# Routing of a mixture-of-experts block in an audio tower, one block of shared-expert pieces sooner in the order of VectorE, ScalarE and TensorE

## The chip, the cores and the metric

The kernel runs on one core of one Trainium2 chip. The metric is device time in microseconds (us) of one launch, from start to end of the program on that core; less is better.

## The reference, cut to what matters

A tokeniser, an attention layer and a feed-forward layer follow one another, each on 2944 tokens (128 sequences of 23) of 512 features. The change is in the third, a mixture of 8 experts with a choice of 2 for each token, beside one shared expert that all tokens pass:

```python
xf = x.reshape(T, dim)
scores = jax.nn.softmax((xf @ gate_w).astype(jnp.float32), axis=-1)
_, sel = jax.lax.top_k(scores + expert_bias[None, :], TOPK)
top_scores = jnp.take_along_axis(scores, sel, axis=1)
flat_sel = sel.reshape(-1)
counts = jnp.bincount(flat_sel, length=E).astype(jnp.int32)
order = jnp.argsort(flat_sel, stable=True)
token_idx = order // TOPK
routed_in = xf[token_idx] * top_scores_sorted[:, None]
h = jax.nn.silu(jax.lax.ragged_dot(routed_in, w1, counts)) * jax.lax.ragged_dot(routed_in, w3, counts)
routed_out = jax.lax.ragged_dot(h, w2, counts)
out = jax.nn.silu(xf @ sw1) * (xf @ sw3) @ sw2
out = out.at[token_idx].add(routed_out)
```

## The kernel before, in words

The order of the work is written out by hand: each engine has its own program, and semaphores join them. Within one engine everything runs in program order, so a wait holds up all that stands behind it.

**Shared expert.** The tokens are cut into 8 windows of 368, each of 3 tiles (128, 128 and 112 tokens). A window has 4 pieces m of the hidden width (three of 128 columns and one of 64) and 3 down groups j, one for each tile. For a piece, TensorE does `gate_and_up` (24 matmuls in line 1629, 12 for the last piece), ScalarE a Silu (line 1537), VectorE the product `hidden` (1708), ScalarE its high part (1544), VectorE its low part (1714). The first down group then needs the low parts of all four pieces (TensorE's wait at line 1645 is for piece 3), and VectorE adds each group's result to `h_sb` (1721); the groups use two banks of `y_ps` in turn, so the third needs the first addition done. Windows 0 to 3 run in `shared_steps`, interleaved with the normalisation, transposition and gate matmuls of the 24 tiles (step i of unit u; the last unit, u = 4, has window 3 beside the last four gate results, which `logits` receives in line 1729). Windows 4 to 7 follow without that company.

**Routing.** All on VectorE in `on_vector`, 24 tiles by 8 experts in one instruction each, every step waiting for the one before (`then`). In order: softmax (1803 to 1808, with ScalarE's Exp in line 1588, which needs another function table than Silu), bias (1810), two choices (1820 to 1827), the counts (1829 to 1832), the weights for the payload (1836, 1837); then TensorE's 25 small matmuls for the ranks and totals (`count_ranks`, lines 1688 to 1695); then VectorE's first block of each expert (1842 to 1851), the slot of each choice (1852 to 1857) and each block's expert (1861 to 1865). These stand between the additions of window 3 and the pieces of window 4. `count_ranks` stands after the first down group of window 4.

**From slots to experts.** GpSimd (`on_gpsimd`) waits for `slots_ready` to reach 4: one for each choice's slots, one for the experts' list, one for the step after it. It then issues 48 indirect DMAs (line 1507), two for each tile, which write token and weight of each choice to a `table` in HBM. When all have landed it reads the first block's 256 entries (2016), gathers those rows (2028), and VectorE scales them (2217); TensorE turns them (2167) and starts the block's gate and up products (2155). 30 such blocks follow, each with its expert's weights, which SyncE loads and ScalarE and VectorE split into high and low parts (2083 to 2094, 2207, 2208). Before the first scaling VectorE has the last additions of window 7 and the low parts of the first two weight chunks in its order.

**SyncE** stores the rows of `h` behind each addition (1430), and loads the first expert's weights once the list is there and tile 21 is reached (line 1426 waits for `slots_ready` 3).

Of the kernel before, what the change touches and what calls it, by code (L numbers as in the profile page):

```python
# [5 lines left out]
ALU = mybir.AluOpType  # L6
# [1201 lines left out]
def route_and_share(nc, sems, gate_w, bias, sw1, sw2, sw3, ident, h_sb, normed_t, rows, table, slots, expert_of, out, h_stored,  # L1208
                    attention):

    with ExitStack() as ctx:
# [221 lines left out]
        def on_gpsimd(pool):  # L1433
# [69 lines left out]
            pool.wait_ge(slots_ready, 4)  # L1503
# [9 lines left out]
        def scalar_steps(act):  # L1513
# [163 lines left out]
        def on_tensor(pe):  # L1677
# [19 lines left out]
            for v in range(SHARED, WIN):  # L1697
                for m in range(MC):
                    gate_and_up(v, m)
                for j in range(TPW):  # L1700
                    down(v, j)
                    if v == SHARED and j == 0:
                        count_ranks()

        def vector_steps(dve):
# [17 lines left out]
            def step(u, i, v):  # L1723
                m = i - 1
                piece = v is not None and 0 <= m < MC
                if at := back(u, i, LOGITS):
# [4 lines left out]
                        .then_inc(logits_ready, 1)  # L1731
                if v is not None and i == 0 and not (known(v) and v == 0):
# [47 lines left out]
        def on_vector(dve, first_expert):  # L1780
            step, multiply, hidden_low, add = vector_steps(dve)
            dve.wait_ge(*attention["h_added"])
            shared_steps(dve, step)


            dve.wait_ge(logits_ready, TILES)
            dve.wait_ge(consts_in, 32)
            dve.wait_ge(consts, 14 + EXPERTS + LIMITS + BLOCKS)
# [14 lines left out]
            then(dve.tensor_reduce(best[:], logits[:], AX.X, ALU.max))  # L1803
            dve.tensor_tensor(work[:], logits[:], over_experts(best[:]), ALU.subtract).then_inc(centred, 1)
            dve.wait_ge(exp_done, 1)
            then(dve.tensor_reduce(best[:], scores[:], AX.X, ALU.add))
            then(dve.reciprocal(slot_f[:], best[:]))
            then(dve.tensor_tensor(scores[:], scores[:], over_experts(slot_f[:]), ALU.mult))

            then(dve.tensor_tensor(work[:], scores[:], over_tiles(bias_row[:]), ALU.add))  # L1810
            add(SHARED - 1, 1)
            add(SHARED - 1, 2)

            def hidden_parts(v, m):
                multiply(v, m)
                hidden_low(v, m)

            for k in range(2):
                hidden_parts(SHARED, k)
# [7 lines left out]
                then(dve.tensor_tensor(chosen[k][:], chosen[k][:], over_experts(valid[:]), ALU.mult))  # L1827
            hidden_parts(SHARED, 2)
            then(dve.tensor_tensor(key[:], chosen[0][:], chosen[1][:], ALU.add))
            dve.tensor_copy(both[:], key[:]).then_inc(counts_ready, 1)  # L1830
            then(dve.tensor_reduce(counts[:], key[:].rearrange("p t e -> p e t"), AX.X, ALU.add))
            dve.tensor_copy(per_row[:], counts[:]).then_inc(counts_ready, 1)
            hidden_parts(SHARED, 3)
            for k in range(2):

                then(dve.tensor_tensor(work[:], chosen[k][:], scores[:], ALU.mult))
                then(dve.tensor_reduce(payload[:, :, k, 1].bitcast(F32), work[:], AX.X, ALU.add))

            add(SHARED, 0)
            dve.wait_ge(ranks_done, 1)  # L1840
            dve.wait_ge(counts_done, 1)
            then(dve.tensor_copy(counts[:], counts_ps))
            wide = [P, EXPERTS, LIMITS]
            then(dve.tensor_tensor(over[:], counts[:].unsqueeze(2).broadcast_to(wide),
                                   limits[:].unsqueeze(1).broadcast_to(wide), ALU.is_gt))
            then(dve.tensor_reduce(blocks[:], over[:], AX.X, ALU.add))
            then(dve.tensor_copy(upto[:], blocks[:]))
            for n in range(1, EXPERTS):
                then(dve.tensor_tensor(upto[:, n:n + 1], upto[:, n - 1:n], blocks[:, n:n + 1], ALU.add))
            then(dve.tensor_tensor(start[:], upto[:], blocks[:], ALU.subtract))  # L1850
            then(dve.tensor_scalar(start[:], start[:], float(SLOTS), None, ALU.mult))
            then(dve.tensor_tensor(rank[:], ranks_ps,
                                   over_tiles(start[:]), ALU.add))
            for k in range(2):
                then(dve.tensor_tensor(work[:], chosen[k][:], rank[:], ALU.mult))
                then(dve.tensor_reduce(slot_f[:], work[:], AX.X, ALU.add))
                dve.tensor_copy(slots[:, k, :], slot_f[:]).then_inc(slots_ready, 1)
                dve.wait_ge(slots_ready, k + 1)

            wide = [P, BLOCKS, EXPERTS]  # L1860
            then(dve.tensor_tensor(passed[:], block_no[:].unsqueeze(2).broadcast_to(wide),
# [489 lines left out]
```

## Time and profile before

| | us |
|---|---|
| three runs, median (lowest to highest) | 1881.25 (1879.27 to 1882.05) |
| the profiled execution, its own time | 1881.21 |
| its span, first to last instruction | 1879.7 |
| TensorE busy | 1788.1 (95%) |
| VectorE busy | 1305.3 (69%) |
| ScalarE busy | 1027.5 (55%) |
| GpSimd busy | 568.4 (30%) |

The mean granted clock of TensorE was 0.978 of full speed. The busy shares are averages over four stages with different limits: tokeniser, attention, shared expert with routing, experts. The change touches only the third, which in the trace ends at about 1366 us, and what follows directly from it. There the timeline of each engine and the chain of waits tell more than the shares. The 1.5 us between span and time of the execution lie outside the instructions.

### The profile page before, as it was taken

What the parts mean: (1) busy time and instruction counts of PE and PEld (TensorE: products, weight loads), DVE (VectorE), ACT (ScalarE), POOL (GpSimd) and SP (SyncE); (2) the same over time, 40 slices, a digit from 0 to 9 for tenths busy, and PEclk for the clock granted to TensorE, in tenths of its full rate; (3) what the DMA queues carried; (4) which work ended last, traced back from release to release, by engine and by line L of the source; (5) the groups of instructions that cost most, each with busy time, mean ns of one, the idle gap of its engine ahead of it and who ended that gap; (6) DMA issues with size and microseconds to landing.
All of it is one profiled execution on the core that took longest, in us unless ns stands there. A gap on an engine that the chain in (4) does not pass through costs nothing. (4 is left out here: it accounts for less than half of the span.)

```text
span 1879.7 us, 35113 instructions
## 1 busy us (share of the span) xinstructions
PE 1788.1 (95%) x10509; PEld 1557.6 (83%) x10509; DVE 1305.3 (69%) x2680; ACT 1027.5 (55%) x2238; POOL 568.4 (30%) x910
## 2 busy tenths in 40 slices
PE   6999599999999999999999988999969999999997
PEld 4788488888888888888888877898869999999996
DVE  4999567777777767777777765545357777777773
ACT  3554365565565555565655564332146666666673
POOL 3555311111111111111111114212735444444543
PEclk9999799999999999999999987999989999999999
DMA  4345432232231231232231226762968888888883
GB/s 136 125 144 167 133 95 65 77 94 62 79 94 62 79 94 58 83 94 60 81 94 56 85 86 153 233 182 66 201 196 238 232 241 238 242 240 229 234 233 70
DMA packets 206701, 255.23 MB, mean 136 GB/s; under 512 B 44864, under 2 KB 162816, under 8 KB 206656
## 3 DMA queue, kind: packets, MB, share of 16 engines
q1 hardware_dynamic: 187024, 209.93, 36.7%
q0 software_dynamic: 19632, 44.75, 11.3%
q8 instruction: 23, 0.38, 0.1%
q14 instruction: 22, 0.18, 0.0%
HBM read 189.49 MB, written 53.06 MB: 129 GB/s over the span
## 5 line engine op out<-in xcount | busy, mean ns | idle before, releaser
L669 POOL TENSOR_TENSOR rs<-var,aminus_half 128x4 f32<-128x4 f32 (+2 forms) x128 | 137.7, 1076 | 758.6 <-DVE var L1020 758.6
L2155 PE MATMUL egu_ps<-ext_hi,ew 128*128 128x256 f32 x1680 | 300.6, 282 | 6.3 <-DVE ext_lo L2222 5.5
L850 PE MATMUL proj_ps<-aw,hn 128*128 (+3 forms) x1146 | 299.2, 401 | 6.2 <-DVE aw L1158 3.5
L850 PE MATMUL proj_ps<-aw,o_t 128*128 (+3 forms) x1152 | 289.7, 400 | 1.4 <-DVE h_sb L1080 1.4
L2155 PEld LDWEIGHTS egu_ps<-ext_hi,ew 128*128 128x128 f32 x1680 | 257.4, 189 | 18.7 <-issue 14.2
L850 PEld LDWEIGHTS proj_ps<-aw,o_t 128*128 128x128 f32 (+1 forms) x1152 | 208.0, 185 | 48.7 <-issue 1.8
L850 PEld LDWEIGHTS proj_ps<-aw,hn 128*128 128x128 f32 (+1 forms) x1146 | 203.5, 186 | 48.5 <-issue 4.5
L2155 PE MATMUL egu_ps<-ext_lo,ew 128*128 128x256 f32 x840 | 235.3, 280 | 0.0
L2207 DVE TENSOR_TENSOR ew<-eraw,ew 128x896 fp32r<-128x896 f32 x120 | 131.1, 1092 | 68.5 <-ACT ew L2094 68.5
L850 PE MATMUL kv_ps<-aw,hn 128*128 (+1 forms) x1152 | 158.5, 283 | 0.6 <-DVE aw L687 0.6
L2155 PEld LDWEIGHTS egu_ps<-ext_lo,ew 128*128 128x128 f32 x840 | 159.0, 189 | 0.0
L850 PEld LDWEIGHTS kv_ps<-aw,hn 128*128 128x128 f32 x1152 | 149.6, 190 | 5.3 <-DVE aw L687 1.3
L724 ACT ACTIVATE e<-turn_ps,other_seq 92x92 f32<-92x92 f32 x512 | 128.1, 330 | 1.3 <-PE turn_ps L850 1.3
L1017 DVE TENSOR_REDUCE ssq<-normed 128x4 f32<-128x512 f32 (+2 forms) x128 | 83.3, 651 | 57.1 <-ACT normed L744 54.2
L1629 PE MATMUL gu_ps<-sxt,sw_hi 128*128 128x368 f32 x448 | 116.7, 335 | 3.5 <-DMA sxt<-normed_t 3.5
L769 ACT CAST o_t<-scratch 128x368 fp32r<-128x368 f32 x128 | 63.9, 499 | 101.2 <-DVE scratch L1055 96.9
L2185 PE MATMUL ey_ps<-ew,ehid_hi 128*128 128x512 f32 x360 | 119.0, 398 | 0.0
L2083 ACT CAST ew<-eraw 128x896 fp32r<-128x896 f32 x120 | 112.7, 939 | 7.8 <-DMA eraw<-in_L_ffn_w 7.8
L2053 POOL DMA_INDIRECT out_dram<-y,dest x60 | 103.2, 1719 | 10.4 <-POOL eturnstile L2051 5.2
L2106 ACT ACTIVATE egated<-egu_ps 128x256 f32<-128x256 f32 x120 | 46.1, 384 | 102.0 <-PE egu_ps L2155 101.1
L761 ACT ACTIVATE scratch<-den_ps 128x368 f32<-128x368 f32 x128 | 60.6, 473 | 70.5 <-PE den_ps L850 70.5
L1011 DVE TENSOR_TENSOR p_lo<-e,p_hi 92x368 fp32r<-92x368 f32 x128 | 68.4, 534 | 42.4 <-ACT p_hi L731 41.0
(225 smaller groups left out, 3962.5 us busy)
## 6 DMA issues: line engine op xcount, KB each, us to landing
hn<-normed_t SPq DMA_DIRECT2D x32, 1472.0 KB, 7.1
eraw<-in_L_ffn_w SPq DMA_DIRECT2D x120, 224.0 KB, 3.1
eraw<-in_L_ffn_w SPq DMA_DIRECT2D x120, 192.0 KB, 3.4
eraw<-in_L_ffn_w SPq DMA_DIRECT2D x90, 256.0 KB, 4.3
sxt<-normed_t SPq DMA_DIRECT2D x8, 1472.0 KB, 8.5
normed_t<-ht POOLq DMA_DIRECT2D x16, 512.0 KB, 4.1
normed_t<-fht SPq DMA_DIRECT2D x16, 512.0 KB, 4.2
xin<-in_x SPq DMA_DIRECT2D x16, 460.0 KB
```

Source lines behind the costliest of these rows:

```text
L669: pool.tensor_tensor(rs[0:R, s, 0:n], var[0:R, s, 0:n], minus_half[0:R, 0:n], ALU.pow)\
L724: one = act.activation(*queries, ACT.Exp, bias=other_seq[:, j:j + 1], scale=float(HD) ** -0.5)
L769: act.copy(o_t[:, 0, :, g * GT:g * GT + GT], o_norm[:].rearrange("p (h t) -> p h t", h=REP))\
L850: mm = pe.matmul(out, lhs, rhs, start=start and n == 0, stop=stop and n == len(pairs) - 1)
L1011: dve.tensor_tensor(p_lo[:, g % 2, :], e[:, g % 2, :], p_hi[:, g % 2, :].bitcast(F32), ALU.subtract)\
L1017: dve.tensor_reduce(ssq[0:R, s, 0:n], normed[0:R, s % 2, 0:n * HD].rearrange("p (h d) -> p h d", h=n), AX.X, ALU.add).then_inc(summed, 1)
L1629: mm = pe.matmul(gu_ps[:, m % 2, k, 0:WT], lhs, rhs, start=c == 0 and q == 0, stop=c == KC - 1 and q == 2)
L2053: pool.indirect_dma_start(out=out[:, :], out_offset=bass.IndirectOffsetOnAxis(ap=dest[:, i, half:half + 1], axis=0), in_=y[:, half, :], in ...
L2083: act.copy(w13_hi[i][:, c], raw[:, c]).then_inc(w_hi_done, 1)
L2155: mm = pe.matmul(gu_ps[:, m, k, :], lhs, rhs[:, i, c, :], start=c == 0 and q == 0, stop=c == KC - 1 and q == 2)
L2185: mm = pe.matmul(y_ps[:, half, :], lhs, rhs[i][:, c, :], start=c == 0 and q == 0, stop=False)
L2207: dve.tensor_tensor(w13_lo[i][:, c], raw[:, c], w13_hi[i][:, c].bitcast(F32), ALU.subtract)
```

## The change

VectorE's routing steps become functions, and these are called earlier. Softmax and bias are moved into the last unit of `shared_steps`, around piece 2 of window 3; the first choice comes behind piece 3 and the second behind the first addition; the counts and payload stand where softmax was finished before; the first blocks, the slots and the experts' list follow pieces 0, 1 and 2 of window 4. ScalarE's Exp moves in front of the Silu of piece 2 of window 3. `count_ranks` moves from behind the first down group of window 4 to behind its piece 0. GpSimd waits for 2 increments of `slots_ready`. All additions of window 4 come behind its pieces. No instruction is added or taken away.

```diff
-            pool.wait_ge(slots_ready, 4)
+            pool.wait_ge(slots_ready, 2)
...
+                if known(u) and u == UNITS and i == LOGITS - 1:
+                    act.wait_ge(centred, 1)
+                    act.activation(scores[:], work[:], ACT.Exp).then_inc(exp_done, 1)
                 if piece:
                     silu(v, m)
...
             shared_steps(act, step)
 
-            act.wait_ge(centred, 1)
-            act.activation(scores[:], work[:], ACT.Exp).then_inc(exp_done, 1)
...
                 for m in range(MC):
                     gate_and_up(v, m)
+                    if v == SHARED and m == 0:
+                        count_ranks()
                 for j in range(TPW):
                     down(v, j)
-                    if v == SHARED and j == 0:
-                        count_ranks()
...
-            def step(u, i, v):
+            def step(u, i, v, logits_complete=None):
...
+                if logits_complete:
+                    logits_complete()
...
+            def with_routing(u, i, v):
+                last = known(u) and u == UNITS
+                step(u, i, v, softmax if last and i == LOGITS - 1 else None)
+                if last and i == LOGITS - 1:
+                    biased_scores()
+                if last and i >= LOGITS:
+                    choose(i - LOGITS)
+            shared_steps(dve, with_routing)
+
+            add(SHARED - 1, 1)
+            add(SHARED - 1, 2)
+            count_choices(1)
+            count_choices(2)
...
+            hidden_parts(SHARED, 0)
+            block_starts()
+            hidden_parts(SHARED, 1)
+            choice_slots()
             hidden_parts(SHARED, 2)
...
+            block_experts()
             hidden_parts(SHARED, 3)
...
+            for j in range(TPW):
+                add(SHARED, j)
```

The bodies of `softmax`, `biased_scores`, `choose`, `count_choices`, `block_starts`, `choice_slots` and `block_experts` are the instructions of before, in the same order among themselves. The line numbers of the changed kernel differ by up to 25 (VectorE's piece is 1709 and 1715 there).

What this does to the order is shown at three places. **VectorE, last unit of the shared steps (window 3).** `logits` is the last gate result, `hidden`, `hid_lo` and `hid_hi` are pieces (64 rows: piece 3), `best` to `work` softmax and bias. Before:

```order
L1729 TENSOR_REDUCE logits<-gate_ps 112x8
L1708 TENSOR_TENSOR hidden<-gu_ps,gated 128x368
L1714 TENSOR_TENSOR hid_lo<-hidden,hid_hi 128x368
L1708 TENSOR_TENSOR hidden<-gu_ps,gated 64x368
L1714 TENSOR_TENSOR hid_hi<-hidden,hid_hi 64x368
L1721 TENSOR_TENSOR h_sb<-y_ps,h_sb 128x512
L1803 TENSOR_REDUCE best<-logits 128x24
L1804 TENSOR_TENSOR work<-logits,best 128x192
L1806 TENSOR_REDUCE best<-scores 128x24
L1807 RECIPROCAL slot_f<-best 128x24
L1808 TENSOR_TENSOR scores<-scores,slot_f 128x192
L1810 TENSOR_TENSOR work<-scores,fbias_row 128x192
```

After:

```order
L1730 TENSOR_REDUCE logits<-gate_ps 112x8
L1804 TENSOR_REDUCE best<-logits 128x24
L1805 TENSOR_TENSOR work<-logits,best 128x192
L1709 TENSOR_TENSOR hidden<-gu_ps,gated 128x368
L1715 TENSOR_TENSOR hid_lo<-hidden,hid_hi 128x368
L1809 TENSOR_REDUCE best<-scores 128x24
L1810 RECIPROCAL slot_f<-best 128x24
L1811 TENSOR_TENSOR scores<-scores,slot_f 128x192
L1812 TENSOR_TENSOR work<-scores,fbias_row 128x192
L1709 TENSOR_TENSOR hidden<-gu_ps,gated 64x368
L1715 TENSOR_TENSOR hid_hi<-hidden,hid_hi 64x368
L1815 TENSOR_REDUCE best<-work 128x24
```

Softmax's first two steps now stand in front of piece 2, the other four between pieces 2 and 3, and the first choice follows piece 3, ahead of the addition.

**VectorE, window 4.** `counts` to `start` are the first blocks, `rank` the first step of the slots. Before, behind all four pieces and the payload:

```order
L1837 TENSOR_REDUCE payload<-work 128x24
L1721 TENSOR_TENSOR h_sb<-y_ps,h_sb 128x512
L1842 COPY counts<-fht_ps 128x8
L1844 TENSOR_TENSOR over<-counts,limits 128x96
L1846 TENSOR_REDUCE blocks<-over 128x8
L1847 COPY upto<-blocks 128x8
L1849 TENSOR_TENSOR upto<-upto,blocks 128x1 x7
L1850 TENSOR_TENSOR start<-upto,blocks 128x8
L1851 TENSOR_SCALAR start<-start 128x8
L1852 TENSOR_TENSOR rank<-gate_ps,start 128x192
L1855 TENSOR_TENSOR work<-chosen,rank 128x192
```

After:

```order
L1709 TENSOR_TENSOR hidden<-gu_ps,gated 128x368
L1715 TENSOR_TENSOR hid_lo<-hidden,hid_hi 128x368
L1839 COPY counts<-fht_ps 128x8
L1841 TENSOR_TENSOR over<-counts,limits 128x96
L1843 TENSOR_REDUCE blocks<-over 128x8
L1844 COPY upto<-blocks 128x8
L1846 TENSOR_TENSOR upto<-upto,blocks 128x1 x7
L1847 TENSOR_TENSOR start<-upto,blocks 128x8
L1848 TENSOR_SCALAR start<-start 128x8
L1709 TENSOR_TENSOR hidden<-gu_ps,gated 128x368
L1715 TENSOR_TENSOR hid_lo<-hidden,hid_hi 128x368
L1851 TENSOR_TENSOR rank<-gate_ps,start 128x192
```

The steps that need the ranks now follow piece 0, and the slots follow piece 1.

**ScalarE, from window 3 on** (`gated` is the Silu, `scores` the Exp; a table load stands at each change of function). Before:

```order
L1537 ACTIVATE gated<-gu_ps 128x368
L1544 CAST hid_hi<-hidden 128x368
L1537 ACTIVATE gated<-gu_ps 64x368
L1544 CAST hid_hi<-hidden 64x368
L1588 ACT_TABLE_LOAD
L1588 ACTIVATE scores<-work 128x192
L1537 ACT_TABLE_LOAD
L1537 ACTIVATE gated<-gu_ps 128x368
```

After:

```order
L1537 ACTIVATE gated<-gu_ps 128x368
L1544 CAST hid_hi<-hidden 128x368
L1551 ACT_TABLE_LOAD
L1551 ACTIVATE scores<-work 128x192
L1537 ACT_TABLE_LOAD
L1537 ACTIVATE gated<-gu_ps 128x368
L1544 CAST hid_hi<-hidden 128x368
L1537 ACTIVATE gated<-gu_ps 64x368
```

The Exp with its two table loads now stands between pieces 1 and 2 of window 3, where it stood between windows 3 and 4.

## Rows read from the trace of the kernel before

**Rows 1.** The chain that ended last, in time: start us, us, engine or DMA, tile.
```profile
1362.87 6.51 DMA table<-payload,slots
1369.87 2.22 DMA entry<-table
...
1373.84 3.44 DMA gathered<-rows,entry
...
1382.64 12.18 PE egu_ps L2155 x84
```

**Rows 2.** Timeline, GpSimd: start us, us, line, operation [idle before <-releaser].
```profile
1301.90 1.09 POOL L1507 DMA_INDIRECT table<-payload,slots  x1 [56.09 <-DVE fturnstile L1865]
```

**Rows 3.** Timeline, VectorE: scaling of the first block's rows.
```profile
1377.31 0.88 DVE L2217 TENSOR_SCALAR gathered<-gathered,entry 128x512 f32<-128x512 f32 x2 [8.45 <-DMA gathered<-rows,entry]
```

**Rows 4.** Timeline, VectorE: window 3, the last shared-expert window before routing.
```profile
1262.72 0.17 DVE L1729 TENSOR_REDUCE logits<-gate_ps 112x8 f32<-112x16 f32 x1
...
1267.07 0.54 DVE L1714 TENSOR_TENSOR hid_lo<-hidden,hid_hi 128x368 fp32r<-128x368 f32 x1 [0.57 <-ACT hid_hi L1544]
1267.96 0.53 DVE L1708 TENSOR_TENSOR hidden<-gu_ps,gated 64x368 f32<-64x368 f32 x1 [0.35 <-ACT gated L1537]
...
1270.42 0.69 DVE L1721 TENSOR_TENSOR h_sb<-y_ps,h_sb 128x512 f32<-128x512 f32 x1 [0.83 <-PE y_ps L1646]
```

**Rows 5.** Stretches of VectorE: us, busy us (instructions), granted clock, DMA share, GB/s.
```profile
1271.03:1271.80 0.77, 0.70 (x3) 1.00 1.02 386
1272.19:1273.70 1.51, 1.37 (x4) 1.00 0.79 297
1281.55:1284.29 2.74, 2.50 (x9) 1.00 0.00 0
1294.79:1297.53 2.74, 2.29 (x14) 1.00 0.20 74
1297.53:1299.91 2.38, 2.14 (x7) 1.00 0.00 0
1299.91:1300.95 1.04, 0.97 (x5) 1.00 0.00 0
```

**Rows 6.** Timeline, ScalarE: window 3, and an earlier table load.
```profile
212.95 1.28 ACT L711 ACT_TABLE_LOAD   x1
214.24 0.60 ACT L744 ACTIVATE normed<-proj_ps 128x512 f32<-128x512 f32 x1
...
1265.45 0.48 ACT L1537 ACTIVATE gated<-gu_ps 128x368 f32<-128x368 f32 x1 [3.22 <-PE gu_ps L1629]
...
1271.80 0.36 ACT L1588 ACTIVATE scores<-work 128x192 f32<-128x192 f32 x1 [1.47 <-DVE work L1804]
```

**Rows 7.** Timeline, TensorE: the wait for piece 3 in windows 3 and 4.
```profile
1269.64 0.50 PE L1645 MATMUL y_ps<-sw_hi,hid_hi 128*128 128x512 f32 x1 [0.16 <-DVE hid_hi L1714]
...
1292.64 0.50 PE L1645 MATMUL y_ps<-sw_hi,hid_hi 128*128 128x512 f32 x1 [1.13 <-DVE hid_hi L1714]
```

**Rows 8.** Stretches of TensorE: the ranks; piece 0 of window 4.
```profile
1293.22:1294.39 1.17, 1.17 (x27) 1.00 1.04 394
1275.28:1279.28 4.00, 4.00 (x26) 1.00 0.00 0
```

**Rows 9.** Stretches: all engines' busy us, granted clock, DMA share, GB/s; landings of table, entry.
```profile
1320.00:1355.00 35.00, 34.84 (x194) 32.57 (x193) 9.25 (x16) 5.88 (x12) 26.79 (x27) 1.00 1.09 197
1365.78:1370.05 4.27, 0.00 (x0) 0.00 (x0) 2.87 (x4) 2.73 (x5) 0.32 (x3) 1.00 0.37 87
1371.00:1374.00 3.00, 0.00 (x0) 0.00 (x0) 0.00 (x0) 0.00 (x0) 1.39 (x3) 0.50 0.02 1
1117.51:1144.82 27.31, 17.51 (x61) 14.85 (x60) 17.54 (x47) 14.53 (x32) 6.96 (x20) 0.50 0.64 197
...
DMA to landing us min/median/max: 2.2/5.1/10.2
...
DMA to landing us min/median/max: 2.2/5.0/6.5
```

More of the change, by code:

```diff
@@ L1782, in on_vector @@
             dve.wait_ge(*attention["h_added"])
[L1783 to L1788, printed above, removed]
             done = 0
@@ L1801, in then, with softmax, biased_scores, choose @@
                 dve.wait_ge(routed, done)
[L1803 to L1819, printed above, removed]
+            def softmax():
+                dve.wait_ge(logits_ready, TILES)
+                dve.wait_ge(consts_in, 32)
+                dve.wait_ge(consts, 14 + EXPERTS + LIMITS + BLOCKS)
+                then(dve.tensor_reduce(best[:], logits[:], AX.X, ALU.max))
+                dve.tensor_tensor(work[:], logits[:], over_experts(best[:]), ALU.subtract).then_inc(centred, 1)
+            def biased_scores():
+                dve.wait_ge(exp_done, 1)
+                then(dve.tensor_reduce(best[:], scores[:], AX.X, ALU.add))
+                then(dve.reciprocal(slot_f[:], best[:]))
+                then(dve.tensor_tensor(scores[:], scores[:], over_experts(slot_f[:]), ALU.mult))
+                then(dve.tensor_tensor(work[:], scores[:], over_tiles(bias_row[:]), ALU.add))
+            def choose(k):
                 then(dve.tensor_reduce(best[:], work[:], AX.X, ALU.max))
@@ L1827, in on_vector, with count_choices @@
                 then(dve.tensor_tensor(chosen[k][:], chosen[k][:], over_experts(valid[:]), ALU.mult))
+            def count_choices(part):
+                if part == 1:
+                    then(dve.tensor_tensor(key[:], chosen[0][:], chosen[1][:], ALU.add))
+                    dve.tensor_copy(both[:], key[:]).then_inc(counts_ready, 1)
+                    then(dve.tensor_reduce(counts[:], key[:].rearrange("p t e -> p e t"), AX.X, ALU.add))
+                    dve.tensor_copy(per_row[:], counts[:]).then_inc(counts_ready, 1)
+                    return
+                for k in range(2):
+                    then(dve.tensor_tensor(work[:], chosen[k][:], scores[:], ALU.mult))
+                    then(dve.tensor_reduce(payload[:, :, k, 1].bitcast(F32), work[:], AX.X, ALU.add))
@@ new lines, in block_starts @@
+            def block_starts():
+                dve.wait_ge(ranks_done, 1)
+                dve.wait_ge(counts_done, 1)
+                then(dve.tensor_copy(counts[:], counts_ps))
+                wide = [P, EXPERTS, LIMITS]
+                then(dve.tensor_tensor(over[:], counts[:].unsqueeze(2).broadcast_to(wide),
+                                       limits[:].unsqueeze(1).broadcast_to(wide), ALU.is_gt))
+                then(dve.tensor_reduce(blocks[:], over[:], AX.X, ALU.add))
+                then(dve.tensor_copy(upto[:], blocks[:]))
+                for n in range(1, EXPERTS):
+                    then(dve.tensor_tensor(upto[:, n:n + 1], upto[:, n - 1:n], blocks[:, n:n + 1], ALU.add))
+                then(dve.tensor_tensor(start[:], upto[:], blocks[:], ALU.subtract))
+                then(dve.tensor_scalar(start[:], start[:], float(SLOTS), None, ALU.mult))
@@ new lines, in choice_slots @@
+            def choice_slots():
+                then(dve.tensor_tensor(rank[:], ranks_ps,
+                                       over_tiles(start[:]), ALU.add))
+                for k in range(2):
+                    then(dve.tensor_tensor(work[:], chosen[k][:], rank[:], ALU.mult))
+                    then(dve.tensor_reduce(slot_f[:], work[:], AX.X, ALU.add))
+                    dve.tensor_copy(slots[:, k, :], slot_f[:]).then_inc(slots_ready, 1)
+                    dve.wait_ge(slots_ready, k + 1)
@@ L1832, in on_vector @@
-            dve.tensor_copy(per_row[:], counts[:]).then_inc(counts_ready, 1)
+            block_experts()
             hidden_parts(SHARED, 3)
[L1834 to L1858, printed above, removed]
```

21 lines of the change are left out of this document (10 added, 11 removed).

## The prediction

> **What bounds the kernel now.** The chain of waits comes first, because it names the work that sets the end. From 1301.9 us on it is not matmuls but GpSimd: 48 scatters of line 1507 one after the other, then the landing of the last, the lookup of the first block's tokens, their gather, and VectorE's scaling of the gathered rows [rows 1]. Only from 1382.64 on is it TensorE, block after block to the end, so a microsecond won before the first scaling at 1377.31 is won for the run. The reader is to see that from the last issue at 1362.87 to the scaling there are 14.44 us of transfers and short GpSimd steps, and that TensorE, done with the shared expert at 1365.78, stands idle behind them [rows 9].
>
> The timeline of GpSimd comes second: the first scatter starts at 1301.90 after 56.09 us of idleness, released by line 1865, VectorE's last routing step [rows 2]. The scatters then take 60.97 us at GpSimd's own pace. So routing sets the start, GpSimd the length, DMA the tail. VectorE's timeline gives the other limit: it had been idle for 8.45 us before the scaling, so it was free at 1368.86 [rows 3].
>
> **The change part by part.** I count in the profiled execution: 1881.2 us, span 1879.7, practically the median of the runs shown (1881.25).
>
> *Softmax in window 3.* The last logits are written at 1262.72 [rows 4]; 0.2 later the maximum and the subtraction can begin, 0.77 for both [rows 5], so ScalarE can begin Exp at 1263.7. On ScalarE the wait stands between pieces 1 and 2, and behind it are queued a table load, the Silu of piece 2 and all that follows. The row of that Silu shows 3.22 us of idleness before 1265.45 [rows 6]. A load takes 1.28 and Exp 0.36 [rows 6]; the first load needs no data and runs from 1262.25 to 1263.53. Exp ends at 1264.1, the second load at 1265.4. It fits, by less than 0.1 us, so I cost it at nothing; without that cover every tenth is a tenth on piece 2. Whether a load leaves a pause behind it is shown by an earlier pair: the load of 212.95 ends at 214.23, and the ACTIVATE starts at 214.24 [rows 6]. The Trainium skill (ScalarE: Activation LUTs, "What ACT_TABLE_LOAD costs") counts about 2.66 us for a switch, 1.28 of load and 1.38 of drain; the trace shows the first and not the second. By the page the two switches would fill an estimated 5.3 us, and piece 2 would be late.
>
> *Scores and first choice.* VectorE starts the low part of piece 2 at 1267.07 and can start something else 0.46 later (it takes 0.54, and as the addition of 1270.42 shows, 0.69 long and followed at 1271.03, the next starts some 0.08 before the end [rows 4]). At 1267.53 it now does the four steps of the biased scores, 1.51 [rows 5], before piece 3, which moves from 1267.96 [rows 4] to 1269.04: **+1.08**. TensorE, which waited for piece 3 until 1269.64 [rows 7], waits until 1270.72. Then the first choice, 2.74 [rows 5], from 1270.60, stands before the first addition of y, which so ends at 1274.05. TensorE's third down group needs the bank that it frees. From the wait to 1275.28, the start of window 4 [rows 8], are 24 matmuls, 0.235 each; the third group is 13 of them behind the wait, at 1273.8: **+0.25**. So window 4 begins 1.33 later, at 1276.6.
>
> *Second choice, counts.* Six steps (2.35, as the seven of the first choice take 2.74) end at 1276.3; two additions, the second behind the third down group, at 1277.5; four steps of the counts, at 0.39 again, at 1279.1, with both inputs of the ranks. TensorE reaches the ranks after piece 0 of window 4, 4.00 long [rows 8], at 1280.6. All other matmuls of that window stand behind this wait; with 1.5 us of cover it costs nothing. Four steps for the payload end at 1280.7, before piece 0 of window 4 is through.
>
> *Ranks and slots.* The ranks take 1.17 on TensorE [rows 8], and now stand ahead of pieces 1 to 3. VectorE ended piece 0 of window 4 at 1281.55, where the first choice began [rows 5]; now at 1282.88. Block starts 2.74, hidden. Piece 1 ends 4.00 + 1.17 after piece 0, at 1288.05. The slots take 2.38 [rows 5], so both are there at 1290.43. Line 1503 now waits for two increments, not for the experts' list behind them; from VectorE's last routing step, ended at 1300.95, GpSimd took 0.95 to start, so now it starts at **1291.4, 10.5 sooner**, and issues its last scatter at 1352.35.
>
> *TensorE at the end.* Piece 2 ends at 1292.05, the experts' list adds 1.04 [rows 5], piece 3 another 1.68 up to TensorE's wait, as from 1267.96 to 1269.64 in window 3: 1294.77, where before it was 1292.64 after 1.13 of idleness [rows 7]. Of these 2.13 the ranks are 1.17, which no longer follow. So the rest of the shared expert, and with it SyncE's stores of h and loads of the first weights, runs **1.0 later**. SyncE's own waits are not reordered.
>
> *The new tail.* VectorE is free for the scaling at 1368.86 + 1.0 = 1369.9, the earliest. With the landings of before (6.51, 2.22, 3.44 and 2.27 of steps between [rows 1]) the rows would be ready at 1366.8. But these transfers now run in another place: before, the lookup and gather ran when DMA was quiet, a share of 0.02 from 1371 to 1374; the last scatter, the lookup and part of the gather now come up to 10 us sooner, next to the stretch that ends at 1355 with 1.09 [rows 9]. The longest landings of the same tiles are 10.2 (any transfer of the table) and 6.5 (lookup or gather) [rows 9]. With these the scaling starts at 1352.35 + 10.2 + 6.5 + 6.5 + 2.27 = 1377.8. In between I take 9.0 for the last scatter, nearer to the long end as it lands amid stores and weight loads; 4.5 for the lookup, as these drain; 4.0 for the gather, near its short row, as little is left by then. Sum 1352.35 + 9.0 + 4.5 + 4.0 + 2.27 = 1372.1. The Trainium skill (DMA: Bandwidth & Descriptors, "Issuing engines are not separate DMA queues") says that transfers begun by SyncE, ScalarE and GpSimd run on the same 16 engines and interleave. By that rule an earlier scatter buys a slower one; without it the sum would end at the 1369.9 of VectorE.
>
> From 1377.3 to 1372.1 is a gain of 5.2. TensorE's clock: the granted clock was still 1.00 in the first 4.3 us after the last shared matmul and 0.50 from 1371 on, the lower of its two levels [rows 9], so the first block began slowly. After the change TensorE still idles about 6 us, so I leave that cost in place; a fall or rise at another moment moves it by an estimated 0.8 either way. **Forecast: 1881.2 - 5.2 = 1876.0 us.**
>
> **The rivals.**
> - *The tail stays slow.* All three transfers at their longest rows: scaling at 1377.8, **1881.7 us**. For it speaks that DMA is full up to 1355 and all of SyncE's traffic moves 1.0 later; against it that it is quiet by 1371 [rows 9].
> - *The tail is free.* The landings of before hold, VectorE's 1369.9 decides: **1873.8 us**. For it: only the last scatter need land early; against: the share of 1.09.
> - *ScalarE's loads do not fit.* If each load held ScalarE for twice its row, piece 2 would start at 1262.23 + 2.56 + 0.36 + 2.56 = 1267.7, 2.3 late, and slots and TensorE with it: gain 2.9, **1878.3 us**. The back-to-back pair of rows 6 speaks against it. It is what the page's drain would do.
> - *Slower: the clock falls in window 3.* TensorE now waits 1.08 more at piece 3 and 0.25 more after it. It kept its full clock through 1.13 of idleness before [rows 7, 8], but not through much over 4.3 us [rows 9]. An earlier slow stretch of this trace, begun amid waits, lasted 27.31 us [rows 9]. A like one here costs half of it, 13.7: VectorE would be free at 1383.6, **1887.5 us**. It outweighs the gain by over 0.2% once the slow stretch passes some 22 us (1369.9 + 11.2 against 1377.3 + 3.8).
> - That the scatter does not start sooner is excluded by its row: VectorE's last routing step alone ended its 56.09 us of idleness [rows 2].
>
> **How the numbers follow.** 0.2%, about what a measurement can tell from no change, is 3.8 us. Forecast case 0.59 (of it 0.05 with a gain under 3.8), free tail 0.15, slow tail 0.17 (0.01 of it beyond +3.8), ScalarE 0.04, clock 0.05. Faster: 0.54 + 0.15 = 0.69. Same: 0.05 + 0.16 + 0.04 = 0.25. Slower: 0.06. The range goes from the free tail with 0.8 from the clock, 1873.0, to 1880.5, which takes in the upper half of the forecast case and part of the slow tail; left out are the clock case, half of the slow tail and a little below.
>
> **What would show it.** Right: the first scatter near 1291.4, released by a slots cast; a Silu at once behind the second table load, at 1265.4; TensorE's wait for piece 3 of window 3 until 1270.7; the last shared matmul 1.0 later; the last scatter's landing longer than 6.51; the scaling near 1372, with VectorE idle some 2 us before it. If VectorE isn't idle there, the tail is free; if the scaling comes after 1376, the tail is slow. A Silu of piece 2 near 1267.7 shows loads that do not fit. A granted clock below 1.00 between 1272 and 1300 shows the clock case. Wrong altogether, if the chain of waits no longer passes through the scatters.

## The result and the profile after

| | before | after |
|---|---|---|
| median of 8 runs each, us (lowest to highest) | 1881.65 (1876.93 to 1887.36) | 1875.45 (1873.76 to 1877.06) |
| ratio, 95% interval | | 0.9967 (0.9954 to 0.998) |
| measured again with the last experiments, median of 17 and 12 runs | 1881.12 | 1875.19 |
| ratio, 95% interval | | 0.9968 (0.9956 to 0.998) |
| profiled execution: its time, span | 1881.21, 1879.7 | 1875.83, 1874.3 |

Faster by 6.2 us, the second time by 5.9; the forecast was 5.2, and it lies within both intervals (0.9972 as a ratio).

The chain of waits of the kernel after still goes through the scatters, and then through these three landings, which answer to [rows 1] (start, length, what):

```profile
1352.84 8.04 DMA table<-payload,slots
...
1361.36 5.61 DMA entry<-table
...
1368.72 4.44 DMA gathered<-rows,entry
...
1378.52 12.64 PE egu_ps L2180 x84
```

All three landings are longer than before: 8.04 for 6.51, 5.61 for 2.22, 4.44 for 3.44. The last row is the first block. Where the time was won is seen on GpSimd, as in [rows 2]:

```profile
1292.20 1.09 POOL L1507 DMA_INDIRECT table<-payload,slots  x1 [44.91 <-DVE slots L1856]
```

It now waits for the cast of the slots (line 1856) and starts 9.70 us sooner on the clock of the trace. The other end of the tail is VectorE, as in [rows 3]:

```profile
1369.95 0.68 DVE L2233 TENSOR_TENSOR ew<-eraw,ew 128x512 fp32r<-128x512 f32 x1
1373.19 0.88 DVE L2242 TENSOR_SCALAR gathered<-gathered,entry 128x512 f32<-128x512 f32 x2 [2.56 <-DMA gathered<-rows,entry]
```

It was free at 1370.63 and waited 2.56 us for the gathered rows, where it had waited 8.45. TensorE, after its last shared matmul, waited for VectorE:

```profile
1367.15 0.40 PE L1647 MATMUL y_ps<-sw_lo,hid_hi 128*112 128x512 f32 x1
1373.82 1.94 PE L2192 MATMUL ext_ps<-ident,gathered 128*128 128x128 f32 x8 [6.27 <-DVE gathered L2242]
1378.52 0.79 PE L2180 MATMUL egu_ps<-ext_hi,ew 128*128 128x256 f32 x2 [2.76 <-DVE ext_lo L2247]
```

**A clock of its own for each trace.** These starts can't be compared as they stand. Line 1730, the reduction that writes the last logits (1729 in the kernel before, [rows 4]), starts at 1262.72 before and 1263.29 after, and in the executions below anywhere from 1259.86 to 1266.63, though all of them have the same program up to there. So from here on "at" counts from that row: start of a row minus start of the last logits' row in the same trace. "To the end" is the span minus the start of the first `egu_ps` matmul.

| | first scatter | last scatter | landing, lookup, gather | scaling | first block | to the end |
|---|---|---|---|---|---|---|
| before | 39.18 | 100.15 | 6.51, 2.22, 3.44 | 114.59 | 119.92 | 497.06 |
| before, second profile | 39.18 | 100.14 | 6.93, 2.22, 3.61 | 115.16 | 120.50 | 494.76 |
| after | 28.91 | 89.55 | 8.04, 5.61, 4.44 | 109.90 | 115.23 | 495.78 |
| after, second profile | 28.92 | 89.58 | 8.49, 5.81, 4.05 | 110.19 | 115.52 | 495.76 |

The scatters start 10.27 sooner and end 10.60 sooner; the scaling comes 4.69 sooner (4.97 in the second pair). So 5.9 of 10.6 us are given back between the last scatter and the scaling. "To the end" differs by 1.28 in the first pair and by 1.00 the other way in the second: it varies without the change.

### The profile page after: what moved, and what is told of

The parts are those of the page before. It is cut to its first block and busy times, and to the rows that moved or that the text cites. A ratio compares the mean times of both kernels' runs of the same rounds, so it can differ in the third digit from the quotient of the medians.

```text
span 1874.3 us, 35115 instructions
## 1 busy us (share of the span) xinstructions
PE 1787.5 (95%) x10509; PEld 1555.8 (83%) x10509; DVE 1305.0 (70%) x2680; ACT 1026.5 (55%) x2238; POOL 569.0 (30%) x910
```

## The experiments

Times of experiments stand beside runs of the kernel before on the same chip. The executions of one kernel are several us apart, mostly for what happens ahead of the last logits, so the total tells 2 to 3 us at best, and the row table tells the rest.

**Undo one part: wait for the list again.**

```diff
-            pool.wait_ge(slots_ready, 2)
+            pool.wait_ge(slots_ready, 4)
```

> The changed kernel, but GpSimd's first scatter waits for four increments again, so for the experts' list behind the slots. In the changed kernel the list and the step behind it end at 1294.07, so the first scatter should start near 1295.0 in place of 1292.20, 2.8 later. Theory (the scatters' chain sets the end, and VectorE, free 2.56 us before the scaling, does not): the scaling comes 1.3 to 2.8 later, the lower end if the tail shortens because SyncE's traffic is further drained; 1876.7 to 1878.2. Rival A (VectorE or TensorE sets the end, and the scatters do not): no change, 1875.4.

Measured: 1876.16 beside 1881.75, 0.9963 (0.9949 to 0.9976). The total can't tell it from the changed kernel. The chain can:

```profile
1358.76 9.53 DMA table<-payload,slots
...
1368.77 3.81 DMA entry<-table
...
1375.24 3.68 DMA gathered<-rows,entry
```

First scatter at 31.70, 2.79 later as expected; last one at 92.13; scaling at 112.32, 2.42 later. So the theory holds: the start is on the path; rival A would have left the scaling at 109.90. The lookup shrank to 3.81 at a later place, where the DMA share over its stretch was 0.42 (0.69 in the changed kernel). The landing grew to 9.53; why is open.

**Keep the new order, give the scatters the old start.**

```diff
-            pool.wait_ge(slots_ready, 2)
+            pool.wait_ge(slots_ready, 4)
+            pool.wait_ge(h_added, (SHARED + 1) * TPW)
```

> The changed kernel with its new order on VectorE, ScalarE and TensorE, but GpSimd holds its first scatter until the three additions of window 4 are done, 1302.20: start near 1303.1, 10.9 later, about where the kernel before has it. Theory (all of the gain comes from the scatters' start, and about 5.9 of the 10.3 us won there are given back to slower landings): last issue 1363.7, landings as in the kernel before (6.51, 2.22, 3.44), scaling 5.0 later than in the changed kernel, 1880.5. Rival A (the gain comes from another place of the order, such as the block stage): 1875.4 to 1877.5. Rival B (the landings of the changed kernel are slow for a reason other than the place where they fall): they stay 8.0, 5.6 and 4.4, scaling 10.9 later, 1886.3.

Measured: 1883.39 beside 1881.75, 1.0003 (0.9991 to 1.0014). The chain, and VectorE's scaling:

```profile
1360.92 8.09 DMA table<-payload,slots
...
1369.50 2.23 DMA entry<-table
...
1373.48 3.50 DMA gathered<-rows,entry
```

```profile
1377.00 0.88 DVE L2243 TENSOR_SCALAR gathered<-gathered,entry 128x512 f32<-128x512 f32 x2 [8.82 <-DMA gathered<-rows,entry]
```

With the scatters from 39.82 the lookup and the gather are back at 2.23 and 3.50, and the whole gain is gone: scaling at 116.25. So the gain comes from the start alone (rival A falls), and the long lookup and gather belong to the place in time (rival B falls for these two). The landing stayed at 8.09, not 6.51, so there the theory missed, and by this run alone rival B could hold for it. The quiet queue of the runs below gives 3.2 with the new order and 3.38 with the old one, so the order by itself does not lengthen it. TensorE ends 1.3 later than in the kernel before (104.36 for 103.06), and window 7's additions and stores with it, and the DMA share over the landing was 0.67 where it had been 0.54; that these lengthened it is argued, not shown.

**Start still sooner.** The slots of the first choice directly behind the block starts, and the scatters of the first choices ahead of the second ones (`choice_slots` now makes the slots of choice 0 alone):

```diff
             block_starts()
+            choice_slots()
             hidden_parts(SHARED, 1)
-            choice_slots()
+            slots_of_choice(1)
...
-            pool.wait_ge(slots_ready, 2)
-            for n in range(TILES):
-                R = ROWS[n % TPW]
-                for k in range(2):
+            for k in range(2):
+                pool.wait_ge(slots_ready, k + 1)
+                for n in range(TILES):
+                    R = ROWS[n % TPW]
```

> The changed kernel, but the slots of the first choice are computed at once behind the block starts, and the scatters of all first choices go ahead of those of the second, each group behind its own increment. The first scatter should start near 1288.7 in place of 1292.20, 3.5 sooner; piece 1 of window 4 comes 0.4 later on VectorE. Theory (what the start wins is partly given back to traffic, 4.7 of 10.3 at the first matmul of the blocks so far): 0.45 of 3.5, and 2.6 at most where VectorE sets the end, so 1.6 to 2.6 sooner, 1872.8 to 1873.9. Rival (the traffic's end near 1360 sets the landing of the last scatter and the lookup, however early they are issued): no change, 1875.4.

Measured: 1875.69 beside 1881.75, 0.996 (0.9946 to 0.9974): no difference from the changed kernel that the total shows.

```profile
1352.02 10.84 DMA table<-payload,slots
...
1363.35 5.31 DMA entry<-table
...
1370.42 4.52 DMA gathered<-rows,entry
```

The last scatter is issued 3.88 sooner (85.67), and 2.80 of that go into its landing, 10.84. The scaling is 1.29 sooner: less than the 1.6 to 2.6 of the theory, though nearer to that than to the nothing of the rival. The end of the landing came 1.08 sooner, so most of the earlier issue, but not all of it, is given back there.

**Take the traffic out of the tail.** In the changed kernel, SyncE's queue in another order (`store_h(a, b)` stores the tiles from a up to b, each behind its addition, as the loop did):

```diff
-            for v in range(SHARED, WIN):
...
-            for n in range(TILES):
...
+            load(SHARED)
+            sp.wait_ge(gu_done, MC * SHARED)
+            load(SHARED + 1)
+            store_h(0, SHARED * TPW)
+            sp.wait_ge(gu_done, MC * (SHARED + 1))
+            load(SHARED + 2)
+            store_h(SHARED * TPW, (SHARED + 1) * TPW)
+            sp.wait_ge(gu_done, MC * (SHARED + 2))
+            load(SHARED + 3)
+            sp.wait_ge(slots_ready, 3)
+            sp.wait_ge(w_lo_done, KC + MC)
+            first_expert(sp)
+            store_h((SHARED + 1) * TPW, TILES)
```

> The changed kernel, with SyncE's queue in another order: the stores of windows 0 to 3 stand behind the load of window 5, those of window 4 behind the load of window 6, and the first expert's weights behind the load of window 7, ahead of the other stores. So little of SyncE's traffic is left at 1350 but the stores of windows 6 and 7. Theory (traffic of SyncE lengthens the last scatter's landing, the lookup and the gather): 8.04, 5.61 and 4.44 fall to the 6.51, 2.22 and 3.44 of the kernel before or below, the rows are there at 1367.3 or sooner, and VectorE, free at 1370.63, sets the scaling: 2.2 to 2.6 sooner, 1872.8 to 1873.2. Rival (the landings do not depend on SyncE's traffic): no change, 1875.4.

Measured: 1873.99 beside 1881.75, 0.9952 (0.9939 to 0.9965). GpSimd's timeline, from the last scatter on:

```profile
1349.45 0.93 POOL L1512 DMA_INDIRECT table<-payload,slots  x1 [0.30 <-issue]
1352.66 0.10 POOL L2035 MEMSET eturnstile<- 128x3 f32 x1 [2.29 <-DMA table<-payload,slots]
...
1355.37 0.19 POOL L2052 TENSOR_TENSOR eturnstile<-eturnstile 128x1 f32<-128x1 f32 x1 [1.50 <-DMA entry<-table]
1356.40 1.03 POOL L2058 DMA_INDIRECT gathered<-rows,entry  x1 [0.84 <-PE gu_ps L1635]
```

The last landing, issued at 1349.45, is awaited until 1352.66, so it takes 3.2; the lookup, issued at 1353.10, 2.2. Then the gather waits 0.84 for TensorE's last gate and up, as its code demands. The stretch in which this happens has almost no transfers. In this and the following rows of stretches stand the length, the busy time and count of TensorE, of its weight loads, of VectorE, ScalarE and GpSimd, then the granted clock, the DMA share and GB/s:

```profile
1350.00:1355.00 5.00, 5.00 (x32) 5.00 (x31) 1.41 (x3) 1.46 (x3) 1.29 (x4) 1.00 0.02 1
```

And VectorE comes to the scaling without a wait:

```profile
1366.56 0.68 DVE L2238 TENSOR_TENSOR ew<-eraw,ew 128x512 fp32r<-128x512 f32 x1
1367.16 0.88 DVE L2247 TENSOR_SCALAR gathered<-gathered,entry 128x512 f32<-128x512 f32 x2
```

Scaling at 107.30, 2.60 sooner than after, at the floor that VectorE's own work behind TensorE sets. The longest gather landing of that stretch is 5.3, so the rows were there by 1363.0. The same scatters, the last issued at 89.59, are followed by a landing and a lookup that are 8.2 us shorter together once SyncE's transfers are elsewhere. Of the 5.9 us given back these two had made 4.92 (1.53 and 3.39), and for them the cause is shown; for the gather's 1.00 this run says nothing, as its landing is known here only as a bound.

**Which traffic?** First only the stores of windows 0 to 4 early, the weights at their old place (against the kernel with the quiet tail):

```diff
             load(SHARED + 3)
-            sp.wait_ge(slots_ready, 3)
-            sp.wait_ge(w_lo_done, KC + MC)
-            first_expert(sp)
-            store_h((SHARED + 1) * TPW, TILES)
+            store_h((SHARED + 1) * TPW, (WIN - 1) * TPW)
+            sp.wait_ge(slots_ready, 3)
+            sp.wait_ge(w_lo_done, KC + MC)
+            first_expert(sp)
+            store_h((WIN - 1) * TPW, TILES)
```

> The changed kernel, with only the stores of windows 0 to 4 ahead; the first expert's weights stand again behind the stores of window 6. Theory (what counts is the traffic still queued when the last scatter is issued, 89.6 after the last logits): the weights no longer queue behind a backlog of stores, so they are issued as soon as window 6 is added, and are mostly through by 92; last landing between 2.5 and 6.5, lookup 2.2 to 4, scaling between the floor at 107.3 and 108.5: 1873.0 to 1874.6. Rival (the weight loads, with their thousands of small packets, and not the stores lengthen the landings): as the changed kernel, scaling at 109.9, 1875.4.

Then only the weights, ahead of all stores (against the changed kernel):

```diff
-                if n == (WIN - 1) * TPW:
+                if n == 0:
                     sp.wait_ge(slots_ready, 3)
```

> The changed kernel, with only the first expert's weights moved, ahead of all stores of h; the stores then fill the queue until the last scatter. Theory (the amount of traffic counts, not its kind): as many bytes are queued before the last scatter's landing as in the changed kernel, so the landings stay long, 8.0, 5.6 and 4.4 with 2 us either way in their sum, scaling at 109.9: 1873.4 to 1877.4. Rival (the weight loads lengthen the landings): landings of 6.5, 2.2 and 3.4 or less, scaling at the floor of 107.3, 1872.8.

Measured, beside 1877.16: 1871.75, 0.9973 (0.9961 to 0.9986), and 1873.8, 0.9981 (0.9967 to 0.9996). GpSimd's resumption after the last landing and after the lookup, and three stretches, of the stores early:

```profile
1359.96 0.10 POOL L2036 MEMSET eturnstile<- 128x3 f32 x1 [6.74 <-DMA table<-payload,slots]
...
1362.65 0.19 POOL L2053 TENSOR_TENSOR eturnstile<-eturnstile 128x1 f32<-128x1 f32 x1 [1.49 <-DMA entry<-table]
```

```profile
1335.00:1355.00 20.00, 19.84 (x107) 17.93 (x106) 6.22 (x11) 3.88 (x8) 13.96 (x15) 1.00 0.41 90
1355.00:1360.00 5.00, 5.00 (x30) 4.78 (x30) 1.74 (x4) 1.46 (x3) 0.04 (x1) 1.00 1.03 273
1360.00:1365.00 5.00, 4.84 (x21) 3.60 (x20) 3.43 (x7) 4.92 (x8) 2.76 (x6) 1.00 0.46 138
```

and of the weights first:

```profile
1359.27 0.10 POOL L2030 MEMSET eturnstile<- 128x3 f32 x1 [6.87 <-DMA table<-payload,slots]
...
1361.96 0.19 POOL L2047 TENSOR_TENSOR eturnstile<-eturnstile 128x1 f32<-128x1 f32 x1 [1.49 <-DMA entry<-table]
```

```profile
1335.00:1355.00 20.00, 19.84 (x107) 17.93 (x106) 6.04 (x11) 3.43 (x7) 13.43 (x14) 1.00 1.04 214
1355.00:1360.00 5.00, 5.00 (x28) 4.49 (x27) 1.82 (x4) 2.20 (x5) 0.44 (x3) 1.00 0.28 74
1360.00:1365.00 5.00, 4.84 (x21) 3.71 (x21) 3.80 (x6) 4.97 (x8) 3.06 (x4) 1.00 0.31 102
```

Both come to the floor, 107.33 and 107.31. In both the last landing was still long, 7.6 and 7.8 (issued at 89.61 and 89.59; GpSimd's row minus the issue, less 0.05), once beside weights alone (a share of 1.03 in 1355 to 1360), once beside stores alone (1.04 in 1335 to 1355; 0.93 over the first 3.5 us of the landing): either kind does it. The expectation for the stores early had 2.5 to 6.5 for this landing and missed it; its lookup and its scaling came as forecast. In both runs the lookup took 2.2: with the weights first the DMA share over it was 0.04, with the stores early 0.41, nearly all of it in its first half (0.72, then 0.10). The expectation for the weights first was right on the landing and wrong on the lookup and the scaling, as the same bytes were through sooner: from 1357.5 to 1360 the share was 0.09, in the changed kernel 1.11. Between 1335 and 1355 they moved at 214 GB/s, in the changed kernel, where the first weights are among them from 1347.92 on, at 167 with nearly the same share (1.04 and 1.11). Why is open. The ratios are nearer to 1 than the rows suggest. For the weights first the scaling is 7.28 sooner than in the kernel before, and the interval of the ratio ends at 6.2 us, so the total does not bear out all of it; that stays open. On that chip the executions of the kernel before alone went from 1869.25 to 1881.43.

**The quiet queue without the change.** The same order of SyncE's queue in the kernel before.

> The kernel before, with its routing order as it was and SyncE's queue in the order of the run with the quiet tail. Counted from the last logits of window 3, the scatters of the kernel before go from 39.18 to the last issue at 100.15, and the scaling comes at 114.59. Theory (the scatters' start and SyncE's traffic together set the end): the last issue stays at 100.15; what follows falls from 14.4 to between 10.2 (2.3, 2.2, 3.4 and 2.3 of steps) and 12.5, since only window 7's stores are left there; scaling at 110.3 to 112.6, 1877.8 to 1879.8. So the quiet queue without the new routing order does not reach the floor of TensorE and VectorE. Rival (the quiet queue alone is what matters, and with it the routing order is worth nothing): 1874.0, as with the new order.

Measured: 1876.38 beside 1877.16, 0.9997 (0.9984 to 1.001).

```profile
1362.02 3.38 DMA table<-payload,slots
...
1365.88 2.60 DMA entry<-table
...
1370.23 3.51 DMA gathered<-rows,entry
```

First and last scatter as before, landing 3.38, scaling at 111.89, 2.70 sooner than before and 4.59 later than with the new order. The total doesn't show the 2.70, the rows do. So the start and the traffic each hold part of the path, and together they reach the floor.

**Move the floor.** In the kernel with the quiet tail, VectorE scales the first block's rows before the last addition, and takes the low parts of the turned rows before those of the last two weight chunks (`first_expert` is now a pair: the low parts of chunk 0, and the scaling).

```diff
-                    if v == WIN - 1 and j == 0:
-                        first_expert(dve)
+                    if v == WIN - 1 and j < 2:
+                        first_expert[j](dve)
...
-                    if front and m == (1 if rear else 0):
+                    if front and m == (1 if rear else 0) and not is_first(front):
                         for half in range(HALVES):
                             scale(half)
+                    elif front and m == 0 and is_first(front):
+                        for half in range(HALVES):
+                            rows_low(half)
```

> The run with the quiet tail, in which the gathered rows were there 5 us before VectorE came to the scaling. Here VectorE scales the first block's rows ahead of the last addition of y, and takes the low parts of the turned rows ahead of the low parts of the last two weight chunks. Theory (with the tail quiet, VectorE's order and no longer the scatters set the first block): TensorE turns the rows at once behind the shared expert, at 104.3 after the last logits in place of 107.9, and starts the block near 108.7, then waits for the last weight chunk; 2.0 sooner in effect, 2 us under the run with the quiet tail. Rival (the weights' low parts set the first block): only the scaling's 0.9 is won.

Measured: 1869.13 beside 1877.16, 0.9961 (0.9945 to 0.9977). And once more, on the chip of the changed kernel's second measurement (0.9968):

> The run with the quiet tail and the scaling first once more, beside the changed kernel on the same chip. Theory (profiles, from the last logits to the end: 605.83 against 611.01): 5.2 us under the changed kernel, ratio to the kernel before 0.994. Rival (the first block's head start is given back while it waits for weights): as the run with the quiet tail alone, 3.0 us under the changed kernel, 0.995.

Measured: 1872.35 beside 1881.12, 0.995 (0.9935 to 0.9965); the changed kernel 1875.19. The scaling moved to 102.83, ahead of the last shared matmul, and the first block to 108.62, 4.0 sooner. But TensorE's timeline shows waits around it:

```profile
1373.09 0.80 PE L2185 MATMUL egu_ps<-ext_hi,ew 128*128 128x256 f32 x2 [3.46 <-DVE ext_lo L2252]
...
1376.28 0.80 PE L2185 MATMUL egu_ps<-ext_hi,ew 128*128 128x256 f32 x2 [0.59 <-DVE ew L2238]
```

and at first the block runs at half clock, for longer than in the run with the quiet tail; the second profile shows the same two waits, and 0.50 and 0.58 again. The first 10 us of the block in two stretches, of this kernel and then of that one:

```profile
1373.09:1378.09 5.00, 4.41 (x17) 3.87 (x18) 3.19 (x5) 1.46 (x2) 2.76 (x3) 0.50 0.96 289
1378.09:1383.09 5.00, 5.00 (x28) 5.00 (x27) 3.50 (x5) 2.03 (x4) 1.06 (x2) 0.58 0.99 348
```

```profile
1372.49:1377.49 5.00, 5.00 (x24) 5.00 (x25) 1.69 (x2) 0.37 (x1) 2.35 (x4) 0.54 0.94 304
1377.49:1382.49 5.00, 5.00 (x46) 5.00 (x45) 3.09 (x6) 4.08 (x8) 0.00 (x0) 1.00 0.81 252
```

"To the end" grew from 495.41 to 497.21 (498.75 in the second profile), so from the last logits to the end it is 605.83 and 607.38 for 608.04: of the 4.0 us of head start 1.8 and 3.3 are given back. What is left, 2.2 and 0.7, lies on both sides of the 0.9 of the first rival, and "to the end" varies by 2.5 without this edit, so theory and rival are not told apart. On the same chip this version is 2.8 us under the changed kernel, near the 3.0 of the second rival, which the quiet queue brings alone by the profiles (608.04 for 611.01); but the interval of its ratio is some 2.8 us either way. From the last logits to the end all three profiles with the quiet tail are shorter than those of the changed kernel (611.01 and 611.28).

**The two kernels once more.**

> The changed kernel itself, measured once more beside the next two. Theory: counted from the last logits of window 3, the first scatter at 28.9, the scaling at 109.9 and the first block at 115.2 as in its first profile, within 1 us where the landings vary; the time from the first block to the end, 495.78 in its first profile and 497.06 in the kernel before, lies anywhere between 494.5 and 497.2 as in the other runs, since the change does not touch it; ratio 0.9967 within 0.0013. Rival (the changed order also shortens the blocks by 1.3 us): that time is again near 495.8 here and again near 497.1 in the kernel before.

> The kernel before once more, for a second profile. Theory: first scatter at 39.2 after the last logits, scaling at 114.6 and first block at 119.9 within 1 us; time from the first block to the end anywhere between 494.5 and 497.2. Rival (the kernel before has slower blocks): near 497.1.

Measured: 1875.19 for the changed kernel (0.9968), 1881.0 for the one execution of the kernel before; the rows stand in the table above. "To the end" is 494.76 in the kernel before this time, and 495.76 in the changed kernel; over the runs that leave VectorE's scaling where it was it goes from 494.52 to 497.06. So the profiles do not bear out the rival.

## Why the prediction was nearly right, point by point

*Softmax and ScalarE.* As forecast, it fits. ScalarE's timeline in window 3:

```profile
1262.82 1.28 ACT L1551 ACT_TABLE_LOAD   x1
1264.27 0.36 ACT L1551 ACTIVATE scores<-work 128x192 f32<-128x192 f32 x1 [0.17 <-DVE work L1805]
1264.65 1.28 ACT L1537 ACT_TABLE_LOAD   x1
1266.02 0.48 ACT L1537 ACTIVATE gated<-gu_ps 128x368 f32<-128x368 f32 x1
```

The second load ends at 1265.93, the Silu of piece 2 starts 0.09 later, and at 2.73 after the last logits, just as before (1265.45 less 1262.72, [rows 4, 6]). The Trainium skill (ScalarE: Activation LUTs, "What ACT_TABLE_LOAD costs") counts 1.38 of drain with each switch; the trace has 1.28 for the load, 0.02 before it and 0.09 behind it, and no room for a drain in these.

*Pieces and TensorE in window 3.* Its two waits, and the first matmul of window 4:

```profile
1271.28 0.50 PE L1646 MATMUL y_ps<-sw_hi,hid_hi 128*128 128x512 f32 x1 [1.22 <-DVE hid_hi L1715]
...
1274.74 0.48 PE L1651 MATMUL y_ps<-sw_hi,hid_hi 128*112 128x512 f32 x1 [0.20 <-DVE h_sb L1722]
...
1277.36 0.33 PE L1630 MATMUL gu_ps<-sxt,sw_hi 128*128 128x368 f32 x1
```

The wait for piece 3 ends at 7.99, before at 6.92 [rows 7]: +1.07 for a forecast of +1.08. The third down group waits 0.20 for the addition (forecast 0.25). Window 4 begins at 14.07 where it was 12.56 [rows 8], so +1.51 for +1.33; the 0.2 left over has no wait in the trace.

*The start.* First scatter at 28.91, forecast 1291.4 or 28.68; last one at 89.55, forecast 89.63. Both hold.

*TensorE at the end.* In window 4 it waits as here:

```profile
1295.68 0.50 PE L1646 MATMUL y_ps<-sw_hi,hid_hi 128*128 128x512 f32 x1 [0.81 <-DVE hid_hi L1715]
```

at 32.39, before at 29.92 [rows 7]; less the 1.17 of the ranks that is +1.30, and the last shared matmul ends at 104.26 for 103.06 [rows 9]: +1.20, forecast +1.0. VectorE was free at 107.34, forecast 107.18. Not on the path, as the 2.56 of its wait show.

*The tail: the sum nearly right, its terms mis-sized.* The last landing took 8.04 and 8.49 where 9.0 was taken; the gather 4.44 and 4.05 where 4.0 was; **the lookup 5.61 and 5.81 where 4.5 was**. That step failed: it took the traffic to drain while the lookup ran. The windows show that it had not:

```profile
1272.00:1300.00 28.00, 26.99 (x160) 23.85 (x159) 19.12 (x56) 3.91 (x8) 5.98 (x7) 1.00 0.28 64
1335.00:1355.00 20.00, 19.85 (x107) 17.95 (x106) 5.84 (x10) 3.77 (x8) 14.50 (x15) 1.00 1.11 167
1360.00:1365.00 5.00, 4.84 (x21) 3.64 (x21) 3.36 (x6) 3.36 (x6) 0.91 (x3) 1.00 0.88 233
1367.55:1373.82 6.27, 0.00 (x1) 0.03 (x1) 3.50 (x6) 2.09 (x3) 2.92 (x4) 0.77 0.52 135
```

At 1360 to 1365 the share was still 0.88: the last of the first expert's weights was issued only at 1358.53, and window 7's stores came in from 1363.25. That the sum came so near is partly luck: the three values were picked between a short and a long row, and the landing, taken 1.0 and 0.5 too long, made up for much of the lookup, taken 1.1 and 1.3 too short. Together 18.09 for 17.5, so the scaling was at 109.90 for a forecast 109.38, and the gain there 4.69 (4.97 in the second pair) for 5.2. That transfers do it was argued then and is shown now: the first two of these landings take 3.2 and 2.2 with SyncE's transfers elsewhere. The runs agree with the Trainium skill (DMA: Bandwidth & Descriptors, "Issuing engines are not separate DMA queues"), by which SyncE's and GpSimd's transfers interleave on the same engines.

*The clock.* The granted clock stayed at 1.00 from 1272 to 1300, so the clock rival did not come. It fell in the idle stretch behind the shared expert, as before [rows 9], and the first block's 84 matmuls took 12.64 (row of 1378.52 in the chain above) where they took 12.18 [rows 1]: the cost stayed in place, as taken, within the 0.8.

*The rest.* The total was 6.2 and 5.9 sooner, 1.5 and 1.0 more than the scaling. No profile puts this anywhere: "to the end" was 1.28 shorter in one pair and 1.00 longer in the other. It is within the intervals, some 2.4 us either way, and stays open.

## What to carry to other kernels

Before costing an earlier start, write down what else is on the DMA engines at the place to which the chain's transfers move: here 10.6 us of earlier issue were worth 4.7, and one reordering of another engine's queue gave 2.6 of the rest. Ask when that queue really runs dry, not when its last transfer is issued. And when executions of the same program differ by more than the effect, count from an instruction just ahead of the change: two profiles of one kernel then agree within 0.6 us up to the first block, where totals of single runs on one chip are up to 12 apart.

## What the runs showed of the hardware beyond that

The time up to the last logits, in which no kernel here differs, went from 1259.86 to 1266.63 us between profiles. One place of it lies between 1183.3 and 1190.1, first in the changed kernel's profile and then in that of the kernel before:

```profile
1183.30:1190.10 6.80, 2.71 (x18) 2.62 (x17) 2.35 (x7) 1.30 (x2) 1.02 (x4) 0.75 1.08 361
```

```profile
1183.30:1190.10 6.80, 6.70 (x37) 5.57 (x36) 3.38 (x11) 1.53 (x3) 1.03 (x4) 1.00 1.02 326
```

In the first TensorE was busy for 2.71 of 6.80 us at a mean granted clock of 0.75, between its two levels of full and half speed: it waited 4.09 us for the transfer of a window's tokens (`sxt`), beside a DMA share of 1.08. In the second it was busy for 6.70 at full clock. In the second profiles of the two kernels it was busy for 6.80 at 0.60 (changed) and 3.11 at 1.00 (before), so this differs from execution to execution, whatever the kernel.

The small transfers' price beside a busy queue was the other surprise. The lookup, 2 KB, took 2.20 to 2.23 us where the mean DMA share over its own stretch was 0.03 to 0.07, 2.60 at 0.32, 3.81 at 0.42, and 5.31 to 5.81 at 0.69 to 0.80. The 2.2 at 0.41 of the stores early, with the transfers in its first half, shows that the mean share alone does not set it.
